# A retention-style attention layer of a fused kernel: GroupNorm of the next image, the rotation of k and the ScalarE copies placed at other steps of the loop

## The chip, the cores and the metric

The kernel runs on one core of a Trainium2 chip, as one program of one launch. The metric is the device time of an execution in microseconds (us), lower is better. Three executions of the kernel before took 2419.6 to 2424.6 us, with a median of 2422.8 us.

## What is computed

The reference has two layers; the change touches the first alone. For 8 images of 1024 tokens and 256 channels, layer 0 computes (cut from the reference; H = 8 heads of 32):

```python
x = x + _L0_conv_ref(_gn(x), ...)              # _gn: GroupNorm of 32 groups of 8 channels, over all tokens
q = (xf @ Wq.T) ; k = (xf @ Wk.T * SCALING) ; vr = (xf @ Wv.T)      # per head
qr = theta_shift(q, sin_q, cos_q) ; kr = theta_shift(k, sin_k, cos_k)
qk = jnp.einsum('bhqd,bhkd->bhqk', qr, kr) * mask[None]
den = jnp.clip(jnp.abs(qk).sum(-1, keepdims=True), 1.0, 50000.0)
out = jnp.einsum('bhqk,bhkd->bhqd', qk / den, vr).transpose(0, 2, 1, 3)
out = (out - mu) / jnp.sqrt(var + LN_EPS) * ln_g + ln_b             # per head
out = jax.nn.gelu(out.reshape(B, L, H * HD), approximate=False) @ Wo.T
```

Layer 1 (causal attention and eight experts on the result) follows, and takes the span after about 960 us.

## The kernel before

Layer 0 is written as 32 **phases** P, four for each image b = P // 4, with p = P % 4. A phase handles one group of four heads and one half of the queries (512 tokens). It has eight **steps** kt = 0 to 7, one for each 128 keys; S = 8 P + kt counts them through. Each engine has its own program, a loop over S (GpSimd: over P), written out by hand. An engine runs its instructions in the order written, and semaphores hold one engine until another has done.

What one step does:

- TensorE (PE): `scores(S + 1)`, 12 matmuls into both score banks, after VectorE is through with both of them (`prod_ready`); then the step's side tasks (`side_tasks`, in two parts); then `weighted(S)` (the product with v) and, in some steps, `sums` (row sums of the absolute values).
- VectorE (DVE): `products(S, 0)` and `products(S, 1)` (scores times mask, line L573), after `scores(S)`; then its side work of that step.
- ScalarE (ACT): `absolute(S, 0)` and `absolute(S, 1)` (L766) with side work between and behind them.
- GpSimd (POOL): adds pairs of absolute values, rotates q and k (`rotate`, `rotated`), subtracts for the low halves (`low`), scales the heads.

Side work of a phase, with its step before the change:

- q of the next phase: projected by PE at kt 0, copied by ACT at kt 1 (`take`, L744), shuffled by DVE at kt 1 (`shuffle`, L563), rotated by POOL, its high half taken by ACT at kt 2 (`high`, L749).
- k for the next pair of phases: projected by PE at kt 3, copied by ACT at kt 4 between the two absolutes (`take`, L744, tile `t1k`), shuffled by DVE at kt 5, rotated by POOL. Phases 0 to 29 have it (`has_kv`).
- v: projected at kt 5, copied by ACT at kt 6.
- The phase before: `take_num` (ACT, kt 0), `take_den` (ACT, kt 2), `squares` and `take_heads` (ACT, kt 2 and 3), `clip_den` and `variance` (DVE, kt 3), `transpose_z` (PE, kt 7).
- The image before: `out_proj` (PE, kt 4) and `add_residual` (DVE, kt 6). Image 0 (P = 0 to 3) has no image before it; P = 30 has two of each.
- GroupNorm of the next image b + 1: `statistics` (four pieces) at p = 0; `aggregate`; then, at p = 1 (`has_gn`, 7 phases): `group_sums` on PE (gn1), five small DVE instructions in `group_mean` (L626 to L632), `group_sums` again (gn2), one in `group_var` (L636), two on POOL in `group_rstd`; then `normalise` on ACT (four instructions of 128x512, L788), two at the end of p = 1 and two in p = 2.

q, k, v, gn1, gn2 and dT share one PSUM bank (`pA`). `a_tasks` is their order; a task waits in `a_free` until the one before it in that list has been read out of the bank.

Of the kernel before, what the change touches and what calls it, by code (L numbers as in the profile page):

```python
# [14 lines left out]
ACT = mybir.ActivationFunctionType  # L15
# [69 lines left out]
def layer0(nc, ctx, banks, at, after, x, xT, wqT, wkT, wvT, woT, lng, lnb, window, rowscale, cosT, sinT, avg8, ident, x1):  # L85
# [23 lines left out]
    def has_gn(P):  # L109
        return P % 4 == 1 and P // 4 + 1 < B  # L110
# [33 lines left out]
    b_tasks = []  # L144
    for P in range(PHASES):
        a_tasks += [("q", P)] if has_q(P) else []
        a_tasks += [("gn1", P)] if has_gn(P) else []
        a_tasks += [("dT", P - 1)] if P else []
        a_tasks += [("k", P)] if has_kv(P) else []
        a_tasks += [("gn2", P)] if has_gn(P) else []  # L150
        a_tasks += [("v", P)] if has_kv(P) else []
        b_tasks += [("nT", P - 1)] if P else []
        b_tasks += [("o", *o) for o in outs(P)]
        b_tasks += [("zT", P - 1)] if P else []
# [104 lines left out]
    def sync(sp):  # L259
        for n in range(4):  # L260
            k, cut = n // 2, slice(QC * (n % 2), QC * (n % 2) + QC)
            sp.dma_start(raw[:, k, cut], xT[0, 128 * k:128 * k + 128, cut]).then_inc(raw_in[n], 16)
        for dst, src in ((avg[:], avg8), (wk[:], wkT.rearrange("(k p) n -> p k n", p=128)),
                         (wv[:], wvT.rearrange("(k p) n -> p k n", p=128)),
                         (wq[:], wqT.rearrange("(k p) n -> p k n", p=128))):
            sp.dma_start(dst, src).then_inc(weights_in, 16)
        for dst, src in ((sin_sb[:], sinT), (cos_sb[:], cosT), (scales[:], rowscale)):
            sp.dma_start(dst, src).then_inc(tables_in, 16)
        for dst, src in ((win[:, 0:H // 2], window[:, 0:H // 2]), (idn[:], ident),
                         (lngb[:, 0:1], lng), (lngb[:, 1:2], lnb),  # L270
                         (wo[:], woT.rearrange("(k p) n -> p k n", p=128))):
            sp.dma_start(dst, src).then_inc(consts, 16)

        sp.wait_ge(first_hi, K0 + 1)
        sp.dma_start(win[:, H // 2:H], window[:, H // 2:H]).then_inc(window_in, 16)

        def load_x(b, c, half):

            if b or c:
                sp.wait_ge(xo_out[half], 16 * (2 * b + c))  # L280
            t0 = QC * c + 256 * half
            sp.dma_start(xo[half][:], x[b, t0:t0 + 256, :].rearrange("(t p) e -> p t e", p=128)).then_inc(xo_in[half], 16)

        def store_x(b, c, half):
            sp.wait_ge(o_added, o_order[b, c, half] + 1)
            t0 = QC * c + 256 * half
            sp.dma_start(x1[b, t0:t0 + 256, :].rearrange("(t p) e -> p t e", p=128), xo[half][:]).then_inc(xo_out[half], 16)

        for P in range(PHASES):
            b, p = P // 4, P % 4  # L290
            if P == 0:
                sp.wait_ge(first_xn, 4)
                sp.dma_start(raw[:], xT[1].rearrange("(k p) t -> p k t", p=128)).then_inc(x_in, 16)
            if p == 3 and b + 2 < B:
                sp.wait_ge(xn_ready, 4 * (b + 1))
                sp.dma_start(raw[:], xT[b + 2].rearrange("(k p) t -> p k t", p=128)).then_inc(x_in, 16)
            if P == PHASES - 4:
                sp.wait_ge(xn_ready, 4 * (B - 1))
                after.load_first(sp)
            if P == PHASES - 2:  # L300
                sp.wait_ge(prod_ready, 2 * KT * P)
                after.load_weights(sp)
            if p == 1 and b > 0:
                load_x(b - 1, 1, 0)
            if p == 2 and b > 0:
                load_x(b - 1, 1, 1)
            if p == 3:
                load_x(b, 0, 0)
            for o in outs(P):
                store_x(*o)  # L310
            if p == 3:
                load_x(b, 0, 1)

        def tail():
            for half in range(2):
                store_x(B - 1, 0, half)
                load_x(B - 1, 1, half)
            for half in range(2):
                store_x(B - 1, 1, half)

        r.sync_tail = tail

    def tensor(pe):
# [165 lines left out]
        def side_tasks(P, kt, part):  # L489
# [11 lines left out]
            if kt == 3 and has_kv(P):  # L501
                if part == 0:
                    a_free(("k", P))
                    if G >= 2:
                        pe.wait_ge(xn_ready, 4 * (G // 2) - 2 + 2 * half)
                project(wk, G % 2, half, (part,))
            if kt == 1 and part == 1 and has_gn(P):
                a_free(("gn1", P))
                group_sums(mv[:, :, 0], agg_done, b + 2)
            if kt == 4 and outs(P):  # L510
                out_proj(*outs(P)[0], (part,))
            if kt == 4 and part == 1 and has_gn(P):
                a_free(("gn2", P))
                group_sums(gvar[:], gvar_ready, b + 2)
            if kt == 5 and len(outs(P)) == 2:
# [41 lines left out]
    def vector(dve):  # L557
# [53 lines left out]
                    dve.wait_ge(raw_in[n], 16)  # L611
                nc.vector.bn_stats(stats[:, k, s, :], raw[:, k, 512 * s:512 * s + 512]).then_inc(stats_done, 1)

        def statistics_at(b):
            return (0, 2, 4, 7) if b > 0 else (4, 5, 6, 7)

        def aggregate(b):
            dve.wait_ge(stats_done, 4 * (b + 1))
            dve.sem_inc(waited, 1)
# [72 lines left out]
        for S in range(KT * PHASES):  # L692
            P, kt = S // KT, S % KT
            b, p = P // 4, P % 4
            stats_next = b + 1 < B
            if S == 2 * KT:
                dve.wait_ge(window_in, 16)
            products(S, 0)
            products(S, 1)
            if kt == 1 and has_q(P):  # L700
                shuffle(prep_q(P))
            if kt == 2 and has_gn(P):
                group_mean(b + 1, a_order["gn1", P])
            if kt == 3 and P > 0:
                clip_den(P - 1)
                variance(P - 1)
            if kt == 5 and has_kv(P):
                shuffle(prep_k(P))
            if kt == 5 and has_gn(P):
                group_var(b + 1, a_order["gn2", P])  # L710
            if kt == 5 and len(outs(P)) == 2:
                add_residual(*outs(P)[0])
            if kt == 6 and outs(P):
                add_residual(*outs(P)[-1])
            if kt in statistics_at(b) and p == 0 and stats_next:
                statistics(b + 1, (statistics_at(b).index(kt),))
            if kt == 0 and p == 1 and stats_next:
                aggregate(b + 1)
            after.early_vector(dve, PHASES - P, kt)
        last = PHASES - 1  # L720
# [16 lines left out]
    def scalar(act):  # L737
# [42 lines left out]
        def take_heads(P):  # L780
            nc.scalar.activation(tA[:].rearrange("p t c -> p (t c)"), pB[:], ACT.Copy).then_inc(heads_taken, 1)

        def normalise(b, half):

            act.wait_ge(grstd_ready, 2 * (b + 1))
            cut = slice(QC * half, QC * half + QC)
            for k in range(2):
                nc.scalar.activation(xn[:, k, cut], raw[:, k, cut], ACT.Identity, bias=gshift[:, k:k + 1],  # L788
                                     scale=grstd[:, k:k + 1]).then_inc(xn_ready, 1)

        def gelu(P):
            g, c = P // 2 % 2, P % 2
# [24 lines left out]
        for S in range(KT * PHASES):  # L817
            P, kt = S // KT, S % KT
            b, p = P // 4, P % 4
            if kt == 3 and P > 0:  # L820
                take_heads(P - 1)
            absolute(S, 0)
            if kt == 0 and P > 0:
                take_num(P - 1)
            if kt == 1 and has_q(P):
                take(prep_q(P), a_order["q", P], 1.0)
            if kt == 2 and P > 0:
                take_den(P - 1)
            if kt == 4 and has_kv(P):
                take(prep_k(P), a_order["k", P], SCALING)  # L830
            if kt == 6 and has_kv(P):
                v_take(a_order["v", P], (P // 2 + 1) % 2, P % 2)
            absolute(S, 1)
            if kt == 0 and P > 1:
                gelu(P - 2)
            if kt == 1 and P > 0 and has_kv(P - 1):
                high(prep_k(P - 1))
            if kt == 2 and P > 0:
                squares(P - 1)
            if kt == 2 and has_q(P):  # L840
                high(prep_q(P))
            if kt == 7 and p == 1 and b + 1 < B:
                normalise(b + 1, 0)
            if kt == 5 and p == 2 and b + 1 < B:
                normalise(b + 1, 1)
            after.early_scalar(act, PHASES - P, kt)
        last = PHASES - 1
        take_num(last)
# [12 lines left out]
    def gpsimd(pool):  # L861
# [77 lines left out]
        for P in range(PHASES):  # L939
# [10 lines left out]
            if P > 0:  # L950
                scale_heads(P - 1)
            pair(P, 4)
            if has_gn(P):
                group_rstd(P // 4 + 1)
            if has_kv(P):
                rotate(prep_k(P), P % 2)
                rotated(prep_k(P))
            after.early_gpsimd(pool, PHASES - P)
        scale_heads(PHASES - 1)

# [1346 lines left out]
```

## Time and profile before

| | value |
|---|---|
| median of three executions | 2422.8 us |
| profiled execution, its time / its span | 2422.8 us / 2421.0 us |
| PE busy / DVE busy | 2350.1 us / 1752.1 us |
| ACT busy / POOL busy | 1477.0 us / 1055.2 us |
| layer 0 / layer 1 | about the first 960 us / the rest |

The page is read from its busy times and slices to the chain that ended last. Since layer 0 repeats nearly the same 29.3 us phase 32 times, the trace is best read there: one phase in order of time on each engine, with the idle time ahead of each instruction and what ended it.

### The profile page before, as it was taken

What the parts mean: (1) busy time and instruction counts of PE and PEld (TensorE: products, weight loads), DVE (VectorE), ACT (ScalarE), POOL (GpSimd) and SP (SyncE); (2) the same over time, 40 slices, a digit from 0 to 9 for tenths busy, and PEclk for the clock granted to TensorE, in tenths of its full rate; (3) what the DMA queues carried; (4) which work ended last, traced back from release to release, by engine and by line L of the source; (5) the groups of instructions that cost most, each with busy time, mean ns of one, the idle gap of its engine ahead of it and who ended that gap; (6) DMA issues with size and microseconds to landing.
All of it is one profiled execution on the core that took longest, in us unless ns stands there. A gap on an engine that the chain in (4) does not pass through costs nothing.

```text
span 2421.0 us, 38654 instructions
## 1 busy us (share of the span) xinstructions
PE 2350.1 (97%) x14870; PEld 1616.7 (67%) x14870; DVE 1752.1 (72%) x2704; ACT 1477.0 (61%) x2123; POOL 1055.2 (44%) x766
## 2 busy tenths in 40 slices
PE   8999999999999998999999899999999999999999
PEld 3334444444444443899899778888888888888887
DVE  6777777777777777677766666777777766677775
ACT  4777777777777777466565455555555555555554
POOL 4898898888898987133332101111111111001110
PEclk9999999999999999999999999999999999999999
DMA  6434444444444443254345310000000000000000
GB/s 238 97 79 105 88 111 95 110 88 110 94 111 88 92 106 91 73 92 93 67 100 79 84 53 27 27 27 27 27 27 27 27 27 27 27 27 9 18 27 18
DMA packets 89270, 165.73 MB, mean 68 GB/s; under 512 B 21488, under 2 KB 62840, under 8 KB 80768
## 3 DMA queue, kind: packets, MB, share of 16 engines
q1 hardware_dynamic: 80016, 97.21, 15.2%
q0 software_dynamic: 9072, 66.06, 13.5%
q8 instruction: 118, 1.93, 0.3%
q14 instruction: 64, 0.52, 0.1%
HBM read 71.93 MB, written 25.26 MB: 40 GB/s over the span
## 4 chain that ended last, share of the span: by engine, by line
PE 92%; DVE 4%; issue 2%; ACT 1%; POOL 0%; another core or an unknown queue 0%; DVEq 0%; ACTq 0%
PE scores L429 10%; PE scores L1760 10%; PE scores L1762 10%; PE scores L1761 10%; PE pairC L442 9%; PE pairD L358 5%; PE pairC L461 4%; PE pairD L367 3%; PE pairD L407 3%; PE pairC L1760 2%; DVE l_prod L573 2%; PE pairC L1762 2%; PE pairC L1761 2%; PE pairD L1760 2%; PE pairD L1762 2%; PE pairD L1761 2%
## 5 line engine op out<-in xcount | busy, mean ns | idle before, releaser
L573 DVE TENSOR_TENSOR l_prod<-scores,l_window 128x1024 f32<-128x1024 f32 x512 | 603.1, 1220 | 201.5 <-PE scores L429 194.8
L766 ACT ACTIVATE l_absp<-l_prod 128x1024 f32<-128x1024 f32 x512 | 527.3, 1052 | 167.0 <-DVE l_prod L573 100.6
L2150 POOL TENSOR_TENSOR e_xnorm<-e_res,e_scale 128x1024 f32<-128x1024 f32 x16 | 39.0, 2435 | 775.8 <-DMA e_res<-t2T_scratch 775.8
L1919 ACT ACTIVATE e_r<-scores,e_bn,e_rs 128x512 f32<-128x512 f32 x256 | 197.9, 779 | 275.1 <-PE scores L1762 275.0
L895 POOL TENSOR_TENSOR l_absp<-l_absp,l_absp 128x1024 f32<-128x1024 f32 x126 | 298.6, 2394 | 9.5 <-ACT l_absp L766 9.5
L2026 DVE CAST e_h1hi<-e_r 128x512 fp32r<-128x512 f32 x256 | 147.8, 577 | 209.4 <-ACT e_r L1919 209.3
L1929 ACT ACTIVATE e_r<-scores,e_bn,e_rs 128x512 f32<-128x512 f32 x250 | 194.7, 781 | 136.9 <-PE scores L1762 135.6
L442 PE MATMUL pairC<-l_prod,l_v 128*32 128x512 f32 x2048 | 272.7, 605 | 0.0
L2053 DVE TENSOR_TENSOR e_r<-e_r,e_wbc 128x512 f32<-128x512 f32 x250 | 170.9, 691 | 84.7 <-ACT e_r L1929 84.7
L429 PEld LDWEIGHTS scores<-l_qhi,l_khi 32*128 32x128 f32 x1024 | 49.4, 181 | 268.0 <-DVE l_prod L573 207.2
L2028 DVE TENSOR_TENSOR e_h1lo<-e_r,e_h1hi 128x512 fp32r<-128x512 f32 x256 | 208.4, 814 | 8.8
L1760 PE MATMUL scores<-e_h1hi,e_whi 128*128 128x512 f32 x512 | 200.7, 392 | 3.7 <-DVE e_h1lo L2028 3.7
L1938 ACT ACTIVATE e_h2hi<-e_r 128x512 fp32r<-128x512 f32 x250 | 154.9, 628 | 80.5 <-DVE e_r L2053 79.4
L1762 PE MATMUL scores<-e_h1hi,e_wlo 128*128 128x512 f32 x512 | 200.2, 391 | 0.0
L1761 PE MATMUL scores<-e_h1lo,e_whi 128*128 128x512 f32 x512 | 200.1, 391 | 0.0
L1760 PE MATMUL scores<-e_xhi,e_whi 128*128 128x512 f32 x512 | 199.5, 390 | 0.0
L1761 PE MATMUL scores<-e_xlo,e_whi 128*128 128x512 f32 x512 | 199.2, 389 | 0.0
L1762 PE MATMUL scores<-e_xhi,e_wlo 128*128 128x512 f32 x512 | 199.2, 389 | 0.0
L2058 DVE TENSOR_TENSOR e_h2lo<-e_r,e_h2hi 128x512 fp32r<-128x512 f32 x250 | 168.0, 688 | 10.6 <-ACT e_h2hi L1938 3.0
L429 PE MATMUL scores<-l_qhi,l_khi 32*128 32x512 f32 x1024 | 129.3, 493 | 47.7 <-DVE l_prod L573 46.5
L461 PE MATMUL pairC<-l_absp,l_ones 128*32 128x512 f32 x1040 | 129.1, 592 | 0.0
L1760 PEld LDWEIGHTS scores<-e_h1hi,e_whi 128*128 128x128 f32 x512 | 96.6, 189 | 25.2 <-issue 4.8
(265 smaller groups left out, 5215.1 us busy)
## 6 DMA issues: line engine op xcount, KB each, us to landing
l_absp<-l_absp POOLq DMA_DIRECT2D x63, 1024.0 KB, 7.1
l_xo<-in_x SPq DMA_DIRECT2D x32, 256.0 KB, 2.7
x_scratch<-l_xo SPq DMA_DIRECT2D x32, 256.0 KB, 2.1
l_xa<-x_scratch SPq DMA_DIRECT2D x8, 1024.0 KB, 8.4
l_xr<-x_scratch SPq DMA_DIRECT2D x8, 1024.0 KB, 5.5
t2T_scratch<-l_xt SPq DMA_DIRECT2D x8, 1024.0 KB, 14.4
e_scale<-rows_scratch SPq DMA_DIRECT2D x16, 512.0 KB, 4.1
e_res<-t2T_scratch SPq DMA_DIRECT2D x16, 512.0 KB, 5.0
```

The costliest lines, as they stand in the source:

```text
L429: mm = nc.tensor.matmul(sc[h // 2][:, h % 2, :], k[g][rows, 128 * kt:128 * kt + 128], q[c][rows, :], start=(n == 0), stop=(n == 2))
L442: mm = nc.tensor.matmul(num[32 * h:32 * h + 32, :], vsb[P // 2 % 2][:, kt, 32 * h:32 * h + 32], prod[2 * (S % 2) + h // 2][:, h % 2, :], s ...
L461: mm = nc.tensor.matmul(den[32 * h:32 * h + 32, :], ones[:], absp[steps[-1] % ABS][h // 2][:, h % 2, :], start=first, stop=(n + 1 == units ...
L573: nc.vector.tensor_tensor(prod[2 * (S % 2) + j][:], sc[j][:], win[:, 4 * g + 2 * j:4 * g + 2 * j + 2, w0:w0 + QC], ALU.mult).then_inc(prod ...
L766: nc.scalar.activation(absp[S % ABS][j][:], prod[2 * (S % 2) + j][:], ACT.Abs).then_inc(abs_ready, 1)
L895: nc.gpsimd.tensor_tensor(absp[(S + 1) % ABS][j][:], absp[(S + 1) % ABS][j][:], absp[S % ABS][j][:], ALU.add).then_inc(pair_added, 1)
L1760: nc.tensor.matmul(o, x[0], y[0], start=start, stop=False, skip_group_check=True)
L1761: nc.tensor.matmul(o, x[0], y[1], start=False, stop=False, skip_group_check=True)
L1762: return nc.tensor.matmul(o, x[1], y[0], start=False, stop=stop, skip_group_check=True)
L1919: nc.scalar.activation(r1[:, m, :], p1[m], ACT.Relu, bias=bn_[0][1][:, m, n:n + 1], scale=rs[0][:, m, n:n + 1]).then_inc(r1_ready, 1)
L1929: nc.scalar.activation(r2(b, u)[:, m, :], p2[m], ACT.Relu, bias=bn_[1][1][:, m, n:n + 1], scale=rs[1][:, m, n:n + 1]).then_inc(r2_ready, 1)
L2028: nc.vector.tensor_tensor(h1lo[u % 2][:, m, :], r1[:, m, :], h1hi[u % 2][:, m, :].bitcast(F32), ALU.subtract).then_inc(lo1_ready, 1)
```

## The change

It moves work of layer 0 between steps and joins four instructions into two; nothing else is changed.

- `a_tasks`: gn1 comes after k and gn2 after v (before: gn1 after q, gn2 after k).
- PE: gn1 at kt 4, before `out_proj` (was kt 1); gn2 at kt 7, behind `transpose_z` (was kt 4).
- DVE: `group_mean` at kt 4 (was 2), `shuffle` of k at kt 4, behind it (was 5), `add_residual` at kt 5 (was 6), `group_var` at kt 7 (was 5); `statistics` at kt 5, 6, 7 and 0 of the next phase (was 0, 2, 4, 7), `aggregate` at kt 2 (was 0).
- ACT: `take_num` and `take_den` ahead of `absolute(S, 0)` in their steps; `take_heads` at the end of kt 2 instead of the start of kt 3; `normalise` as two instructions of 128x1024 at kt 1 and kt 2 of p = 2.
- POOL: `group_rstd` behind the rotation of k.
- SP: the next image is loaded at p = 0 of this one (was p = 3 of the one before).

```diff
         a_tasks += [("q", P)] if has_q(P) else []
-        a_tasks += [("gn1", P)] if has_gn(P) else []
         a_tasks += [("dT", P - 1)] if P else []
         a_tasks += [("k", P)] if has_kv(P) else []
+        a_tasks += [("gn1", P)] if has_gn(P) else []
+        a_tasks += [("v", P)] if has_kv(P) else []
         a_tasks += [("gn2", P)] if has_gn(P) else []
-        a_tasks += [("v", P)] if has_kv(P) else []
...
-            if P == 0:
-                sp.wait_ge(first_xn, 4)
-                sp.dma_start(raw[:], xT[1].rearrange("(k p) t -> p k t", p=128)).then_inc(x_in, 16)
-            if p == 3 and b + 2 < B:
-                sp.wait_ge(xn_ready, 4 * (b + 1))
-                sp.dma_start(raw[:], xT[b + 2].rearrange("(k p) t -> p k t", p=128)).then_inc(x_in, 16)
+            if p == 0 and b + 1 < B:
+                if b == 0:
+                    sp.wait_ge(first_xn, 4)
+                else:
+                    sp.wait_ge(xn_ready, 2 * b)
+                sp.dma_start(raw[:], xT[b + 1].rearrange("(k p) t -> p k t", p=128)).then_inc(x_in, 16)
...
-                        pe.wait_ge(xn_ready, 4 * (G // 2) - 2 + 2 * half)
+                        pe.wait_ge(xn_ready, 2 * (G // 2))
                 project(wk, G % 2, half, (part,))
-            if kt == 1 and part == 1 and has_gn(P):
+            if kt == 4 and part == 0 and has_gn(P):
                 a_free(("gn1", P))
                 group_sums(mv[:, :, 0], agg_done, b + 2)
             if kt == 4 and outs(P):
                 out_proj(*outs(P)[0], (part,))
-            if kt == 4 and part == 1 and has_gn(P):
+            if kt == 7 and part == 1 and has_gn(P):
                 a_free(("gn2", P))
                 group_sums(gvar[:], gvar_ready, b + 2)
...
-            if kt == 2 and has_gn(P):
-                group_mean(b + 1, a_order["gn1", P])
             if kt == 3 and P > 0:
                 clip_den(P - 1)
                 variance(P - 1)
-            if kt == 5 and has_kv(P):
+            if kt == 4 and has_gn(P):
+                group_mean(b + 1, a_order["gn1", P])
+            if kt == 4 and has_kv(P):
                 shuffle(prep_k(P))
-            if kt == 5 and has_gn(P):
+            if kt == 5 and outs(P):
+                add_residual(*outs(P)[0])
+            if kt == 6 and len(outs(P)) == 2:
+                add_residual(*outs(P)[1])
+            if kt == 7 and has_gn(P):
                 group_var(b + 1, a_order["gn2", P])
-            if kt == 5 and len(outs(P)) == 2:
-                add_residual(*outs(P)[0])
-            if kt == 6 and outs(P):
-                add_residual(*outs(P)[-1])
-            if kt in statistics_at(b) and p == 0 and stats_next:
-                statistics(b + 1, (statistics_at(b).index(kt),))
+            if kt in (5, 6, 7) and p == 0 and stats_next:
+                statistics(b + 1, (kt - 5,))
             if kt == 0 and p == 1 and stats_next:
+                statistics(b + 1, (3,))
+            if kt == 2 and p == 1 and stats_next:
                 aggregate(b + 1)
...
-        def normalise(b, half):
+        def normalise(b, k):
...
-            cut = slice(QC * half, QC * half + QC)
-            for k in range(2):
-                nc.scalar.activation(xn[:, k, cut], raw[:, k, cut], ACT.Identity, bias=gshift[:, k:k + 1],
-                                     scale=grstd[:, k:k + 1]).then_inc(xn_ready, 1)
+            nc.scalar.activation(xn[:, k, :], raw[:, k, :], ACT.Identity, bias=gshift[:, k:k + 1],
+                                 scale=grstd[:, k:k + 1]).then_inc(xn_ready, 1)
...
-            if kt == 3 and P > 0:
-                take_heads(P - 1)
-            absolute(S, 0)
             if kt == 0 and P > 0:
                 take_num(P - 1)
+            if kt == 2 and P > 0:
+                take_den(P - 1)
+            absolute(S, 0)
             if kt == 1 and has_q(P):
                 take(prep_q(P), a_order["q", P], 1.0)
-            if kt == 2 and P > 0:
-                take_den(P - 1)
+            if kt == 2 and p == 2 and b + 1 < B:
+                normalise(b + 1, 1)
...
+            if kt == 1 and p == 2 and b + 1 < B:
+                normalise(b + 1, 0)
             if kt == 2 and P > 0:
                 squares(P - 1)
             if kt == 2 and has_q(P):
                 high(prep_q(P))
-            if kt == 7 and p == 1 and b + 1 < B:
-                normalise(b + 1, 0)
-            if kt == 5 and p == 2 and b + 1 < B:
-                normalise(b + 1, 1)
+            if kt == 2 and P > 0:
+                take_heads(P - 1)
...
             pair(P, 4)
-            if has_gn(P):
-                group_rstd(P // 4 + 1)
             if has_kv(P):
                 rotate(prep_k(P), P % 2)
                 rotated(prep_k(P))
+            if has_gn(P):
+                group_rstd(P // 4 + 1)
```

## Rows read from the trace of the kernel before

**Rows 1.** Stretches: us, busy PE, PEld, DVE, ACT, POOL, clock, DMA share, GB/s

```profile
146.00:907.00 761.00, 735.93 (x6150) 320.75 (x6152) 583.75 (x696) 565.47 (x699) 680.50 (x506) 1.00 0.44 99
```

**Rows 2.** Waits, 30 to 950 us: engine line <- releaser: total, times, longest

```profile
PEld scores L429 <- DVE l_prod L573: 201.0, 202, 2.6
DVE l_t L563 <- ACT l_t L744: 19.9, 31, 1.9
```

**Rows 3.** DVE in order of time, phase 5 (p = 1): start, us, [idle before]

```profile
174.98 2.35 DVE L573 TENSOR_TENSOR l_prod<-scores,l_window 128x1024 f32<-128x1024 f32 x2 [0.66 <-PE scores L429]
...
181.37 0.01 DVE L563 LOAD_MASK_SELECT l_t<-l_t  x1 [0.59 <-ACT l_t L744]
...
182.23 2.36 DVE L573 TENSOR_TENSOR l_prod<-scores,l_window 128x1024 f32<-128x1024 f32 x2
184.50 0.15 DVE L626 TENSOR_SCALAR l_gneg<-pairD 128x2 f32<-128x2 f32 x1
...
185.02 0.16 DVE L632 TENSOR_TENSOR l_gvar<-l_mv,pairD 128x2 f32<-128x2 f32 x1
185.68 2.35 DVE L573 TENSOR_TENSOR l_prod<-scores,l_window 128x1024 f32<-128x1024 f32 x2 [0.50 <-PE scores L429]
...
189.11 2.35 DVE L573 TENSOR_TENSOR l_prod<-scores,l_window 128x1024 f32<-128x1024 f32 x2 [0.18 <-PE scores L429]
192.92 2.36 DVE L573 TENSOR_TENSOR l_prod<-scores,l_window 128x1024 f32<-128x1024 f32 x2 [1.45 <-PE scores L429]
...
196.85 2.35 DVE L573 TENSOR_TENSOR l_prod<-scores,l_window 128x1024 f32<-128x1024 f32 x2 [0.87 <-PE scores L429]
```

**Rows 4.** PE in order of time, phase 5 and the start of phase 6

```profile
175.45 1.06 PE L442 MATMUL pairC<-l_prod,l_v 128*32 128x512 f32 x8
...
192.79 1.99 PE L407 MATMUL pairD<-l_wo,l_z 128*128 128x256 f32 x8
194.63 0.28 PE L374 MATMUL pairD<-l_gvar,l_avg 128*128 128x2 f32 x2
194.84 1.07 PE L442 MATMUL pairC<-l_prod,l_v 128*32 128x512 f32 x8
...
204.22 0.65 PE L396 MATMUL pairD<-l_ident,l_tA 128*128 128x128 f32 x4
```

**Rows 5.** ACT in order of time, the same phase

```profile
176.24 1.06 ACT L766 ACTIVATE l_absp<-l_prod 128x1024 f32<-128x1024 f32 x1 [0.94 <-DVE l_prod L573]
177.21 0.58 ACT L770 ACTIVATE l_tA<-pairC 128x512 f32<-128x512 f32 x1
...
179.68 1.06 ACT L766 ACTIVATE l_absp<-l_prod 128x1024 f32<-128x1024 f32 x1 [0.28 <-DVE l_prod L573]
180.64 0.58 ACT L744 ACTIVATE l_t<-pairD 128x512 f32<-128x512 f32 x1
...
188.86 0.63 ACT L749 ACTIVATE l_qhi<-l_t 128x512 fp32r<-128x512 f32 x1 [2.03 <-POOL l_t L877]
...
192.71 0.58 ACT L744 ACTIVATE l_t1k<-pairD 128x512 f32<-128x512 f32 x1
```

**Rows 6.** ACT, the last phase with a copy of k (phase 29)

```profile
896.30 0.58 ACT L744 ACTIVATE l_t1k<-pairD 128x512 f32<-128x512 f32 x1
```

**Rows 7.** DVE in order of time, that phase: kt 5

```profile
896.50 2.36 DVE L573 TENSOR_TENSOR l_prod<-scores,l_window 128x1024 f32<-128x1024 f32 x2 [1.46 <-PE scores L429]
```

**Rows 8.** DVE, phase 3 (image 0, no `out_proj`): kt 5 and kt 6

```profile
134.70 2.35 DVE L573 TENSOR_TENSOR l_prod<-scores,l_window 128x1024 f32<-128x1024 f32 x2 [1.46 <-PE scores L429]
...
138.15 2.36 DVE L573 TENSOR_TENSOR l_prod<-scores,l_window 128x1024 f32<-128x1024 f32 x2 [0.42 <-PE scores L429]
```

**Rows 9.** ACT, phase 3: the copy of k

```profile
134.49 0.58 ACT L744 ACTIVATE l_t1k<-pairD 128x512 f32<-128x512 f32 x1
```

**Rows 10.** ACT, 0 to 960 us by groups: count, busy, mean ns, idle before

```profile
L788 ACT ACTIVATE l_xn<-l_raw,l_gshift,l_grstd 128x512 f32<-128x512 f32 x28 | 21.1, 799 | 0.0
```

**Rows 11.** DVE, `statistics` by its tile: ns min/median/max, first and last start

```profile
L612 DVE BATCH_NORM_STATS2 l_stats<-l_raw x32: 667/683/695, 3.5 to 760.0; 128x6 f32<-128x512 f32 x32
```

More of the change, by code:

```diff
@@ L290, in sync @@
             b, p = P // 4, P % 4
-            if P == 0:
-                sp.wait_ge(first_xn, 4)
-                sp.dma_start(raw[:], xT[1].rearrange("(k p) t -> p k t", p=128)).then_inc(x_in, 16)
-            if p == 3 and b + 2 < B:
-                sp.wait_ge(xn_ready, 4 * (b + 1))
-                sp.dma_start(raw[:], xT[b + 2].rearrange("(k p) t -> p k t", p=128)).then_inc(x_in, 16)
+            if p == 0 and b + 1 < B:
[4 more added lines that the diff above has]
+                sp.dma_start(raw[:], xT[b + 1].rearrange("(k p) t -> p k t", p=128)).then_inc(x_in, 16)
             if P == PHASES - 4:
-                sp.wait_ge(xn_ready, 4 * (B - 1))
+                sp.wait_ge(xn_ready, 2 * (B - 1))
                 after.load_first(sp)
@@ L612, in statistics @@
                 nc.vector.bn_stats(stats[:, k, s, :], raw[:, k, 512 * s:512 * s + 512]).then_inc(stats_done, 1)
-        def statistics_at(b):
-            return (0, 2, 4, 7) if b > 0 else (4, 5, 6, 7)
         def aggregate(b):
```

## The prediction

> **What bounds the kernel now.** I read four views in turn. The first is the table of stretches: in layer 0 PE is busy for 735.9 of 761 us [rows 1], so it looks like a kernel bound by PE alone, in which small work of DVE and ACT costs nothing. The second, the waits, says otherwise: PE waits 202 times for `products`, 201 us in total [rows 2]. The reason is in the program: `scores(S + 1)` can't begin before both products of S have left the banks, and the products of S + 1 can't begin before those scores. So the third view is DVE in order of time, where the start of each step's first product gives the length of a step.
>
> Two kinds of step are seen there. From 185.68 to 189.11 us is 3.43 us: 2.35 us of products, and 1.08 us until the next scores are there [rows 3]. This is the floor, set by the loop of PE and DVE. From 189.11 to 192.92 is 3.81 us [rows 3]: here PE is behind, as a projection lies between the scores of two steps. The fourth view, PE, shows the same for the next step: `out_proj` 1.99, gn2 0.28 and `weighted` 1.07 us [rows 4], step 3.93 us [rows 3]. A whole phase, from 174.98 to 204.34 us (PE's `transpose_z` at 204.22 stands next to it [rows 4]), takes 29.36 us.
>
> Hence the rule by which I price the edits. DVE side work lies between the last product of a step and the arrival of the next scores, in a gap of 1.08 us (a floor step) or about 1.45 us (a PE step, the idle 1.45 in its row [rows 3]). What ends within the gap is free. What ends later moves every later step, and only a following PE step gives part of it back: 3.81 or 3.83 less 3.43, some 0.4 us.
>
> **The change, part by part.**
>
> **Shuffle of k, kt 5 to kt 4.** DVE runs in order, so this wait stands ahead of the products of kt 5, and behind these PE waits for the next scores. It needs ACT's copy of k. That copy ends late: in phase 5 at 192.71 + 0.58 = 193.29 us [rows 5], 0.37 us after the products of kt 5 have begun at 192.92 [rows 3]. Before, the shuffle came 2.3 us later and never saw this. Why the copy is late: ACT stood idle 2.03 us for POOL's rotated q until 188.86 [rows 5], then has `take_heads` and three absolutes ahead of the copy. No edit shortens that chain. The shuffle of q at kt 1 is the model for what follows: copy ends 180.64 + 0.58 = 181.22 [rows 5], shuffle begins 181.37, next products begin 182.23 [rows 3], 1.01 us from the end of the copy to the products. So kt 5 would begin at 193.29 + 1.01 = 194.30 instead of 192.92: 1.38 us late. Kt 6 then comes a floor step later, at 197.73, where PE alone (without gn2) would have been at 196.75: 0.98 us lost in the phase. The last phase that copies k agrees: copy ends 896.88 [rows 6], products began 896.50 [rows 7], so 1.39 us late. In phases 0 to 3 there is no `out_proj`, kt 5 to 6 is a floor step already (134.70 to 138.15 [rows 8]), and all is lost: copy ends 135.07 [rows 9], 1.38 us. Phase 0 has nothing of the phase before it on ACT, and I price it at nothing.
> Sum: the 20 phases from 4 to 29 without GroupNorm work (4, 6, 7, 8, 10, ..., 28, 29) at 1.0 = 20 us; phases 2 and 3 at 1.4 to 1.5 = 2.9 us.
> Bounds: nothing, if the copy came in time, and 1.4 us × 22 if PE gives nothing back.
>
> **gn1 and `group_mean` to kt 4** (7 phases, p = 1). gn1 waits for the bank, that is for the same copy of k. The release to PE, weight load and matmul until DVE can begin I take at 0.5 us (the matmul alone is 0.28 [rows 4]). `group_mean` takes 184.50 to 185.18, 0.68 us [rows 3]. It stands ahead of the shuffle, so the start of kt 5 is 193.29 + 0.5 + 0.68 + 0.86 (181.37 to 182.23) = 195.33 us, 2.4 us late; PE's `out_proj` is behind gn1, but done by then. Kt 6 at 198.76 instead of 196.85: 1.9 us. Six phases at 1.9 and phase 1, where nothing is given back, at 2.4 = 13.8 us. At kt 2 its 0.68 us lay inside a gap of over 1 us, so nothing is gained by taking it from there.
>
> **gn2 and `group_var` to kt 7.** PE does gn2 after the scores of the next step and after `transpose_z` (204.22, 0.65 us [rows 4]). `group_var` waits for it on DVE, ahead of the products. 204.22 + 0.65 + 0.23 for gn2 + 0.1 for the small instruction and about 0.1 of latency is 205.3 instead of 204.34 [rows 3]: 1.0 us, and a floor step follows. 7 × 1.0 = 7.0 us; bounds 0.5 and 1.5 each. The 0.1 us of PE in kt 4 (3.93 against 3.83) is in the figures above.
>
> **`take_num` and `take_den` first.** `take_num` needs the end of `weighted(7)`, 175.45 + 1.06 = 176.51 [rows 4], while `absolute` could begin at 176.24 [rows 5]. ACT begins its kt 0 work about 0.34 us later, and has 0.28 us of idle ahead of 179.68 [rows 5] to make up for it: 0 to 0.1 us on the copy of q, which DVE already waits for (19.9 us in 31 times [rows 2]). 30 × 0.04 = 1.2 us; bounds 0 and 30 × 0.34 = 10 us. `take_den` first delays ACT by one absolute, which the 2.03 us of idle before 188.86 [rows 5] takes up. It lets no one start earlier who waits now.
>
> **`normalise` in two.** Four at 0.80 us [rows 10] become two of twice the width, between 0.8 and 1.6 us each; I take 1.25. With `take_den` first the second one just fills the same idle; at worst `variance` and so kt 4 of that phase come 0.5 us later, but the copy of k that kt 5 now waits for doesn't, so nothing adds up. 0 us; at most 7 × 0.5 = 3.5.
>
> The Trainium skill, *Perfetto Trace Analysis*, "Optimizing Scalar/DVE Operations", says that each ScalarE instruction has a fixed data-access cost of about 93 ns on SBUF, so fewer and larger ones are better. By that page the joining alone would save 7 × 2 × 0.093 = 1.3 us of ACT. ACT idles ahead of the copy of q high anyway [rows 5], so the sum has none of it.
>
> **Statistics, residual, POOL, SP.** A piece of `statistics` is 0.68 us [rows 11]; at kt 5 of p = 0 it stands behind `add_residual` (about as long), 1.3 us in a gap that is now 1.08: 6 × 0.1 to 0.25 = 0.6 us. The other places have one such piece each, before and after: nothing. `group_rstd` behind the rotation is the same work in the same stretch of POOL, and its input is there by then. The load of x comes a phase later, but its reader five steps later still; each transfer is one of many, with DMA at 0.44 of its time [rows 1]. Nothing for each; if the load did make `statistics` wait, it would be seen at kt 5 of p = 0.
>
> **Sum.** 20.0 + 2.9 + 13.8 + 7.0 + 1.2 + 0.6 = 45.5 us more. The profiled execution took 2422.8 us (span 2421.0), the same as the median of the three. 2422.8 + 45.5 = 2468.3, so **2468 us**. Layer 1 stays as it is.
>
> **Rivals.**
> (A) *The copy of k is in time.* Some edit on ACT or the longer phase lets it end before the products of kt 4 do, at 191.46 [rows 3], 1.83 us earlier. Then the 22 phases cost nothing, gn1 makes kt 5 2.0 us late (192.92 + 0.5 + 0.68 + 0.86 = 194.96), of which PE gives 0.5 back, and gn2 costs 1.0: 7 × 2.5 + 0.5 for phase 1 + 1.8 for q and statistics = 20 us, 2443 us. Against it: the copy hangs on POOL's rotated q, which hangs on the high half of k at kt 1, tied to the start of kt 1. 7 in 100.
> (B) *ACT falls further behind.* `take_num` first costs the whole 0.34 us in 30 phases and the normalise 0.5 in 7: 10 - 1.2 + 3.5 = 12 us more, 2480 us. For it: the shuffle of q has no slack. Against it: the 0.28 us of idle. 15 in 100.
> (C) *No change.* PE bounds all, and its work is the same. The Trainium skill, *Perfetto Trace Analysis*, "Identifying the Most-Contended Engine", tells to optimise the engine of highest occupancy first; by that PE at 97% would be the only one that counts. By rows the mechanism would be that PE's own matmuls in a phase, 735.9 of 761 us [rows 1], hide DVE's waits: 2423 us. Against it: the 201 us of PE waiting for products [rows 2] and a floor step that is longer than its PE work. 3 in 100.
> (D) *Faster.* The q copy would come earlier, so that the 0.59 us for which DVE waits at kt 1 [rows 3] goes, in a step where PE isn't the later one. It would decide from 0.2 us per phase on, if all the above were hidden; at most 0.28 us of ACT's idle [rows 5] × 30 = 8 us: 2415 us. But PE's projection of q ends that step at the same moment. 3 in 100.
>
> **How the numbers follow.** The forecast has 72 in 100. Its own range: the k term by ± 5 (where the copy ends differs by 0.2 us from phase to phase, and what PE gives back), GroupNorm ± 5, q + 4: 2455 to 2480. To hold 8 in 10 with part of (B) I take 2450 to 2484. A measurement tells 0.2% (about 5 us) from no change; below that counts as the same. Faster 0.03, same 0.04, slower 0.93.
>
> **What the profile after would show.** If right: DVE's shuffle of k waits for ACT's copy about 1.9 us (end of the products of kt 4 to end of the copy) in 22 phases and `group_mean` for gn1 in 7; step 4 to 5 of 5.1 to 5.2 us instead of 3.81, 6.2 in p = 1; step 5 to 6 of 3.43 instead of 3.83; step 7 to 0 in p = 1 of 4.6 instead of 3.61; all others as before. A phase of 30.3 us instead of 29.3, and of 32.3 at p = 1 (1.0 of it between kt 7 and kt 0). It would be wrong if the copy of k ends earlier in its phase, or if a following step gives back more than 0.4 us.

## The result

| | before | after |
|---|---|---|
| median, 4 executions each | 2422.26 us | 2464.47 us (2462.41 to 2467.99) |
| ratio | | 1.0176, 95% interval 1.0158 to 1.0194 |
| profiled execution, time / span | 2422.8 / 2421.0 us | 2467.6 / 2465.8 us |
| PE busy | 2350.1 us | 2364.1 us |
| DVE busy / ACT busy | 1752.1 / 1477.0 us | 1751.0 / 1471.6 us |

The kernel became 42 us slower, against 45.5 forecast; 2464.47 us lies inside the forecast range of 2450 to 2484 us. DVE and ACT have no more work than before, so the loss is waiting, and some matmul time. The chain of waits says on whom (the page of the kernel after, its chain that ended last, then its waits between 30 and 990 us; a row is: who waited, for whom, total us, times, longest):

```profile
PE 87%; DVE 5%; issue 3%; ACT 3%; POOL 2%; DVEq 0%; ACTq 0%; POOLq 0%
```

```profile
PEld scores L429 <- DVE l_prod L573: 227.5, 198, 3.7
DVE l_t2k L563 <- ACT l_t1k L743: 42.2, 23, 2.2
DVE l_t L563 <- ACT l_t L743: 20.7, 31, 2.1
DVE l_gneg L623 <- PE pairD L374: 16.2, 7, 2.3
DVE l_dmean L633 <- PE pairD L374: 13.7, 7, 2.0
```

Three rows are new. The shuffle of k (`l_t2k`) waits 23 times for ACT's copy, 1.83 us each; `group_mean` (`l_gneg`) waits 7 times, 2.3 us; `group_var` (`l_dmean`) 7 times, 1.96 us. The shuffle of q is as before ([rows 2]: 19.9 us). PE's waits for products grew from 201.0 us [rows 2] to 227.5.

DVE in order of time, phase 5 of the kernel after, kt 4 to kt 0 of the next phase, is to be compared with [rows 3]:

```profile
203.18 2.35 DVE L573 TENSOR_TENSOR l_prod<-scores,l_window 128x1024 f32<-128x1024 f32 x2 [0.19 <-PE scores L429]
207.83 0.16 DVE L623 TENSOR_SCALAR l_gneg<-pairD 128x2 f32<-128x2 f32 x1 [2.30 <-PE pairD L374]
...
208.36 0.16 DVE L629 TENSOR_TENSOR l_gvar<-l_mv,pairD 128x2 f32<-128x2 f32 x1
208.49 0.01 DVE L563 LOAD_MASK_SELECT l_t2k<-l_t1k  x1
208.51 0.73 DVE L563 STREAM_SHUFFLE l_t2k<-l_t1k 128x512 f32<-128x512 f32 x1
209.14 2.34 DVE L573 TENSOR_TENSOR l_prod<-scores,l_window 128x1024 f32<-128x1024 f32 x2
...
212.55 2.35 DVE L573 TENSOR_TENSOR l_prod<-scores,l_window 128x1024 f32<-128x1024 f32 x2 [0.48 <-PE scores L429]
216.44 2.36 DVE L573 TENSOR_TENSOR l_prod<-scores,l_window 128x1024 f32<-128x1024 f32 x2 [1.53 <-PE scores L429]
220.75 0.16 DVE L633 TENSOR_SCALAR l_dmean<-pairD 128x2 f32<-128x2 f32 x1 [1.96 <-PE pairD L374]
220.86 2.36 DVE L573 TENSOR_TENSOR l_prod<-scores,l_window 128x1024 f32<-128x1024 f32 x2
```

Look at the row at 209.14: it has no idle ahead of the products, where the row at 192.92 in [rows 3] had 1.45 us of it, ended by PE. DVE has become the one that is waited for. Step 4 to 5 is 5.96 us (was 3.81), 5 to 6 is 3.41 (3.93), 7 to 0 is 4.42 (3.61). The reason, ACT in the same phase, against [rows 5]:

```profile
202.92 0.63 ACT L748 ACTIVATE l_qhi<-l_t 128x512 fp32r<-128x512 f32 x1 [1.18 <-POOL l_t L874]
...
206.78 0.58 ACT L743 ACTIVATE l_t1k<-pairD 128x512 f32<-128x512 f32 x1
```

The copy of k ends at 207.36, 4.18 us after kt 4 began; before it was 193.29 less 189.11, the same 4.18 us.

In a phase without GroupNorm work (phase 4) the shuffle follows the copy alone:

```profile
173.23 2.36 DVE L573 TENSOR_TENSOR l_prod<-scores,l_window 128x1024 f32<-128x1024 f32 x2 [0.27 <-PE scores L429]
177.49 0.01 DVE L563 LOAD_MASK_SELECT l_t2k<-l_t1k  x1 [1.90 <-ACT l_t1k L743]
177.51 0.74 DVE L563 STREAM_SHUFFLE l_t2k<-l_t1k 128x512 f32<-128x512 f32 x1
178.15 2.33 DVE L573 TENSOR_TENSOR l_prod<-scores,l_window 128x1024 f32<-128x1024 f32 x2
```

**Where the time went, by phases.** From the starts of the products I take the length of the phases, in us. Image 0 (phases 0 to 3) and phase 30 stand apart, since something else happens there:

```
                         phases 0-3   phases 4-29   phase 30   phase 31 up to the products of kt 7
before                     116.9        762.2         31.4       24.8
after                      129.9        791.6         33.0       24.8
```

Of the 44.8 us between the two spans, 29.5 are in phases 4 to 29: 6 phases with GroupNorm work went from 29.36 to 31.80 us (2.44 each), the 20 others from 29.3 to 30.04 (0.74 each). Another 13.0 are in phases 0 to 3, and 1.7 in phase 30. Phases 0 to 3 hold matmuls at half speed. PE in phase 1 after the change, and the stretch from 84 to 89 us (us, busy PE, PEld, DVE, ACT, POOL, granted clock, DMA share, GB/s):

```profile
83.49 0.80 PE L429 MATMUL scores<-l_qhi,l_khi 32*128 32x512 f32 x4 [2.74 <-DVE l_prod L573]
...
85.07 3.78 PE L367 MATMUL pairD<-l_wv,l_xn 128*128 128x128 f32 x16
```

```profile
84.00:89.00 5.00, 5.00 (x32) 4.02 (x28) 2.36 (x2) 1.69 (x3) 5.00 (x4) 0.50 0.13 26
```

The granted clock is 0.50 there, that is 1.2 instead of 2.4 GHz, after PE stood idle 2.74 us ahead of the scores. The projection of v took 3.78 us; at full clock it takes 2.05.

### The profile page after: what moved, and what is told of

Same layout as the page of the kernel before. It is cut to its first block, busy times and chain, and to the rows that moved or that the text cites. A ratio compares the mean times of both kernels' runs of the same rounds, so it can differ in the third digit from the quotient of the medians.

```text
span 2465.8 us, 38640 instructions
## 1 busy us (share of the span) xinstructions
PE 2364.1 (96%) x14870; PEld 1623.2 (66%) x14870; DVE 1751.0 (71%) x2704; ACT 1471.6 (60%) x2109; POOL 1054.6 (43%) x766
## 4 chain that ended last, share of the span: by engine, by line
PE 87%; DVE 5%; issue 3%; ACT 3%; POOL 2%; DVEq 0%; ACTq 0%; POOLq 0%
PE scores L1757 9%; PE scores L1758 9%; PE scores L1759 9%; PE scores L429 9%; PE pairC L442 8%; PE pairD L358 4%; PE pairC L461 4%; DVE l_prod L573 3%; PE pairD L367 3%; PE pairD L407 2%; PE pairC L1757 2%; PE pairC L1758 2%; PE pairC L1759 2%; PE pairD L1757 2%; PE pairD L1758 2%
```

## The experiments

Each was run against the kernel before on its chip. The sums by phases stand together behind the last of them.

**1. The shuffle of k alone moved.** The kernel before with:

```diff
+            if kt == 4 and has_kv(P):
+                shuffle(prep_k(P))
...
-            if kt == 5 and has_kv(P):
-                shuffle(prep_k(P))
```

> The kernel before with one edit: DVE's shuffle of k at kt 4 instead of kt 5. Theory (DVE then waits for ACT's late copy of k): kt 5 starts 4.95 us after kt 4 instead of 3.81 in phases 1 to 29, about 0.7 us lost per phase from 4 on, 1.2 us in 1 to 3, so 22 us and up to 5 more if the clock falls in phases 1 to 3: 2444 to 2450 us. Rival 1 (GroupNorm's two new waits are the loss): 2423 to 2427 us. Rival 2 (the ScalarE order is the loss): 2423 us.

2459.55 us, ratio 1.0146 (1.0128 to 1.0164). The mechanism is there: the shuffle waits 57.6 us in 30 times for the copy, and step 4 to 5 is 4.93 to 5.03 us, except where something else stands behind the shuffle. Both rivals fall: the GroupNorm and the ACT order are those of before. But the size is above my range. One part is in the profile, DVE in phase 4:

```profile
172.27 0.01 DVE L563 LOAD_MASK_SELECT l_t2k<-l_t1k  x1 [1.94 <-ACT l_t1k L744]
172.29 0.74 DVE L563 STREAM_SHUFFLE l_t2k<-l_t1k 128x512 f32<-128x512 f32 x1
172.93 0.68 DVE L612 BATCH_NORM_STATS2 l_stats<-l_raw 128x6 f32<-128x512 f32 x1
173.52 2.34 DVE L573 TENSOR_TENSOR l_prod<-scores,l_window 128x1024 f32<-128x1024 f32 x2
```

The statistics of kt 4, which this kernel keeps from before, now stand behind the late shuffle and make kt 5 another 0.6 us late in six phases (5.5 us instead of 4.95). Phases 4 to 29 take 22.6 us more, where the whole change takes 29.5. The other part is 8.7 us in phases 0 to 3. Phases 1 and 3 have 1.15 us each of it, from the shuffle; most of the rest is in phases 0 and 2, where the clock fell (it was 0.79 from 28 to 36 us, 0.93 from 36 to 60 us and 0.85 from 108 to 116 us, and phase 0 has steps of 5.48 and 5.46 us).

**2. The shuffle of k alone moved back.** The changed kernel with:

```diff
-            if kt == 4 and has_kv(P):
-                shuffle(prep_k(P))
+            if kt == 5 and has_kv(P):
+                shuffle(prep_k(P))
             if kt == 5 and outs(P):
```

> The changed kernel with DVE's shuffle of k back at kt 5. Theory: only GroupNorm's waits are left, about 1.0 us at kt 4 and 0.8 us at kt 7 in six phases and 2.3 us in phase 1, together 13 us, 2433 to 2438 us; steps 4 to 5 of 3.81 us outside p = 1. Rival 1 (GroupNorm is the loss): 2455 to 2465 us. Rival 2 (the ScalarE order is the loss): 2455 to 2465 us.

2437.96 us, ratio 1.0056 (1.0040 to 1.0072). Phases 4 to 29 take 773.2 us: 11.0 more than before, 18.4 less than after. Outside p = 1 the phases have their old length (29.3 us). The shuffle waits no more; GroupNorm's two waits are those of the kernel after (waits between 30 and 990 us):

```profile
DVE l_gneg L623 <- PE pairD L374: 16.3, 7, 2.3
DVE l_dmean L633 <- PE pairD L374: 13.6, 7, 2.0
```

So the move of the shuffle costs 18 us there in the company of the other edits, and GroupNorm 11.

**3. Neither the shuffle nor GroupNorm.** As 2, and with gn1, gn2, `group_mean` (kt 2), `group_var` (kt 5) and `aggregate` (kt 0) back, and `statistics` at kt 4 to 7 (the edits of `group_mean` and `group_var`, and the lines that `statistics` and `aggregate` leave, are not printed):

```diff
         a_tasks += [("q", P)] if has_q(P) else []
+        a_tasks += [("gn1", P)] if has_gn(P) else []
         a_tasks += [("dT", P - 1)] if P else []
         a_tasks += [("k", P)] if has_kv(P) else []
-        a_tasks += [("gn1", P)] if has_gn(P) else []
-        a_tasks += [("v", P)] if has_kv(P) else []
         a_tasks += [("gn2", P)] if has_gn(P) else []
+        a_tasks += [("v", P)] if has_kv(P) else []
...
-            if kt == 4 and part == 0 and has_gn(P):
+            if kt == 1 and part == 1 and has_gn(P):
...
-            if kt == 7 and part == 1 and has_gn(P):
+            if kt == 4 and part == 1 and has_gn(P):
...
+            if kt in (4, 5, 6, 7) and p == 0 and stats_next:
+                statistics(b + 1, (kt - 4,))
             if kt == 0 and p == 1 and stats_next:
+                aggregate(b + 1)
```

> The changed kernel with the shuffle of k, gn1, group_mean, gn2, group_var and the statistics back near their old steps (statistics at kt 4 to 7). Left of the change: take_num and take_den first, take_heads, normalise in two, the residual a step earlier, group_rstd behind the rotation, the load of x. Theory: these cost nothing, 2421 to 2426 us. Rival 2 (the ScalarE order costs, 0.34 us in 30 phases): 2432 us or more.

2425.38 us, ratio 1.0003 (0.9993 to 1.0012), and phases 4 to 29 take 762.2 us, as before. What this kernel has of the change costs nothing and brings nothing. The new places of `statistics` and `aggregate` are not in it, but they are in experiment 2, where the phases outside p = 1 kept their 29.3 us. Rival (B) of the prediction, ACT falling behind, has its answer here.

**4. gn2 alone moved.** As 3, with gn2 and `group_var` at kt 7 and v ahead of gn2 in `a_tasks`:

```diff
-            if kt == 4 and part == 1 and has_gn(P):
+            if kt == 7 and part == 1 and has_gn(P):
                 a_free(("gn2", P))
...
-            if kt == 5 and has_gn(P):
+            if kt == 7 and has_gn(P):
                 group_var(b + 1, a_order["gn2", P])
```

> As rest_alone, with gn2 and group_var at kt 7 as in the changed kernel, and nothing else moved. Theory (group_var waits behind transpose_z with the next scores already there): step 7 to 0 of 4.4 instead of 3.6 us in seven phases, 5.6 us, less 0.1 us where gn2 leaves kt 4: 2429 to 2432 us. Rival (gn2's wait is hidden by POOL or PE and only gn1 costs): 2424 to 2426 us.

2429.21 us, ratio 1.0021 (1.0011 to 1.0030). DVE at the end of phase 5:

```profile
200.51 2.35 DVE L573 TENSOR_TENSOR l_prod<-scores,l_window 128x1024 f32<-128x1024 f32 x2 [1.54 <-PE scores L429]
204.81 0.16 DVE L633 TENSOR_SCALAR l_dmean<-pairD 128x2 f32<-128x2 f32 x1 [1.95 <-PE pairD L374]
204.92 2.36 DVE L573 TENSOR_TENSOR l_prod<-scores,l_window 128x1024 f32<-128x1024 f32 x2
```

Step 7 to 0 at p = 1 is 4.41 us instead of 3.61, step 5 to 6 is 3.82 instead of 3.93, and phases 4 to 29 take 4.1 us more than before. Of GroupNorm's 11.0 us this leaves 6.9 for gn1 and `group_mean` in six phases, 1.15 each when the shuffle isn't behind them.

**5. The copy of k earlier.** The changed kernel with ACT's copy ahead of the first absolute of kt 4:

```diff
+            if kt == 4 and has_kv(P):
+                take(prep_k(P), a_order["k", P], SCALING)
             absolute(S, 0)
...
-            if kt == 4 and has_kv(P):
-                take(prep_k(P), a_order["k", P], SCALING)
```

> The changed kernel with ACT's copy of k ahead of the first absolute of kt 4 instead of behind it, so that it ends 0.95 us earlier. Theory (the lateness of the copy is the price): step 4 to 5 falls from 4.95 to 4.0 us, PE's out_proj then sets kt 6, and only GroupNorm's part is left: 2432 to 2438 us. Rival (the place of the shuffle costs by itself, through a shared port or POOL being slowed): 2460 us or more.

2439.01 us, ratio 1.0062 (1.0041 to 1.0083), 1 us above the expected range; the profiled execution was the slowest of the four, 2444.99 us, with three falls of the clock in phases 0, 1 and 3. DVE in phase 7 of this kernel:

```profile
259.43 2.35 DVE L573 TENSOR_TENSOR l_prod<-scores,l_window 128x1024 f32<-128x1024 f32 x2 [0.19 <-PE scores L429]
262.83 0.01 DVE L563 LOAD_MASK_SELECT l_t2k<-l_t1k  x1 [1.05 <-ACT l_t1k L743]
262.85 0.75 DVE L563 STREAM_SHUFFLE l_t2k<-l_t1k 128x512 f32<-128x512 f32 x1
263.49 2.35 DVE L573 TENSOR_TENSOR l_prod<-scores,l_window 128x1024 f32<-128x1024 f32 x2
...
267.05 2.36 DVE L573 TENSOR_TENSOR l_prod<-scores,l_window 128x1024 f32<-128x1024 f32 x2 [0.62 <-PE scores L429]
```

The shuffle is still at kt 4 and still waits, 1.05 us instead of 1.9. Kt 5 comes after 4.06 us, 0.25 late, and kt 6 after another 3.56, so that both steps together take 7.62 us, as before (3.82 + 3.81): PE's `out_proj` gives the quarter back, as its 0.62 us at 267.05 shows. Phases 4 to 29 take 773.5 us, as in experiment 2, though here the shuffle stays moved. So it isn't the place of the shuffle that costs, but the lateness of the copy: 0.95 us earlier is enough, since the following step gives back what is left.

**6, 7. Matmuls in PE's idle stretch of phases 1 to 3.** The changed kernel with matmuls that nobody reads, of 128x256 into bank B, in the place of the missing `out_proj`; eight in the first (`range(4)` in each of two parts), four in the second (`range(2)`):

```diff
+            if kt == 4 and 1 <= P <= 3:
+                if part == 0:
+                    pe.wait_ge(heads_taken, P)
+                for g in range(4):
+                    nc.tensor.matmul(pB[:, 256 * part:256 * part + 256], idn[:], wo[:, g % 2, :], start=True, stop=True)
```

> The changed kernel with eight matmuls of 128x256 that nobody reads on PE at kt 4 of phases 1 to 3, in the place where the later phases have out_proj. Theory (PE's idle of 2.6 to 2.8 us there lets the granted clock fall to 0.5 in phases 1 and 3, and the v projection takes 3.78 instead of 2.05 us): clock 1.0 in phases 1 to 3, steps 5 to 6 and 6 to 7 of 3.43 and 3.9 us, phases 1 and 3 shorter by 2.5 us each, 4 to 5 us in all: 2460 us. Rival (the longer steps come from the transfers at that time or from a wait): phases 1 to 3 stay as long or grow, 2464 us or more.

> The changed kernel with four matmuls of 128x256 instead of eight on PE at kt 4 of phases 1 to 3. Theory (the clock falls because of PE's idle stretch there, and eight were more work than the idle stretch holds): clock 1.0 in phases 1 to 3, and step 5 to 6 back at 3.43 instead of 4.2 us, so phases 1 to 3 take 93 us against 98 in the changed kernel and 95 with eight. Rival (eight were needed, or the clock is indifferent to them): 95 us or more.

2461.85 us (ratio 1.0147, 1.0127 to 1.0166) and 2461.05 us (1.0151, 1.0135 to 1.0167). With eight, phases 1 and 3 are 1.8 and 1.9 us shorter than in the kernel after (2.5 each were expected) and phase 2 is 0.8 us longer: step 5 to 6 grew to 4.17 to 4.38 us, as PE had more work than idle time. With four, PE in phase 1, and 84 to 89 us again:

```profile
79.93 1.97 PE L516 MATMUL pairD<-l_wo,l_ident 128*128 128x256 f32 x8
...
83.81 0.50 PE L429 MATMUL scores<-l_qhi,l_khi 32*128 32x512 f32 x4 [0.92 <-DVE l_prod L578]
...
84.72 2.05 PE L367 MATMUL pairD<-l_wv,l_xn 128*128 128x128 f32 x16
```

```profile
84.00:89.00 5.00, 5.00 (x52) 2.98 (x53) 2.64 (x3) 3.34 (x4) 5.00 (x3) 1.00 0.15 30
```

PE idles 0.92 us instead of 2.74, the clock is 1.00 and the projection 2.05 us long. Phases 1 to 3 took 98.0 us in the kernel after, 95.1 with eight, 92.7 with four, where 93 was expected. But the changed kernel without any filler, traced once more (experiment 8), took 94.2 us there, as its clock fell in phase 1 alone. So 3.8 of the 5.3 us between 98.0 and 92.7 are no more than two executions of one kernel differ by. The medians say no more: 2.75 us between this kernel and the changed one run beside it, with ranges that overlap (2458.5 to 2462.2, and 2459.4 to 2467.9).

**8, 9. Both kernels once more, unchanged.**

> The changed kernel once more, unchanged. Theory: steps from phase 4 to 29 repeat to 0.1 us; what the first four phases and phase 30 lose to the clock differs from execution to execution, so phase 0 may take 29.1 or 31.9 us. Rival (the loss in phase 0 and phase 30 belongs to the change): 31.9 and 33.0 us again.

> The kernel before once more, unchanged. Theory: phases 4 to 29 take 762.2 us again; phase 0 and phase 30 may show the fallen clock here too, with 31.9 and 33.0 us, since their edits cost nothing. Rival (that loss belongs to the change): 29.05 and 31.4 us again.

After: 2463.80 us (ratio 1.0163, 1.0144 to 1.0182). Before: 2424.75 us. Phases 4 to 29 repeat to 0.3 us in both. The rest does not: phase 0 of the changed kernel took 29.04 instead of 31.9 us, and in the kernel before phase 0 took 30.7 instead of 29.05 us (up to 31.9 was held possible) and phase 30 took 32.96 instead of 31.4. Two stretches of the kernel before, the first from the trace shown ahead of the prediction, the second from this repeat:

```profile
925.00:934.00 9.00, 8.84 (x62) 5.70 (x64) 6.15 (x16) 5.86 (x7) 8.47 (x8) 1.00 0.66 146
```

```profile
924.00:934.00 10.00, 8.26 (x51) 4.93 (x47) 6.22 (x15) 7.18 (x9) 8.17 (x8) 0.83 0.64 136
```

The same program was granted 1.00 and 0.83 of the clock in the same place. So the loss in phase 30 doesn't belong to the change. The loss in phase 0 isn't tied to it either, as both kernels have traces with and without one. Its size leaves a doubt: in five of the eight traces with the change's order in phase 0, kt 1 to 2 takes 5.95 to 6.13 us and kt 0 to 1 takes 4.20; in the three with the old order kt 1 to 2 takes 3.81, 5.46 and 5.48 us, and kt 0 to 1 takes 3.5. Whether the change makes the longer fall likelier isn't shown.

**The sums, by phases, in us:**

```
                     phases 0-3   4-29    30
before                 116.9      762.2   31.4
before_again           118.5      762.3   33.0
rest_alone             119.9      762.2   33.0
gn2_alone              117.1      766.3   33.0
k_shuffle_back         120.1      773.2   31.4
k_copy_first           126.5      773.5   31.4
k_shuffle_alone        125.6      784.8   31.3
filler                 127.0      791.7   33.0
filler_half            124.7      792.0   31.3
after_again            123.3      791.9   33.0
after                  129.9      791.6   33.0
```

No version beats the kernel before: the best of them, rest_alone, is the same within its interval.

## Why the prediction was right, and where its terms were off

**The mechanism held.** DVE's in-order shuffle of k before ACT's late copy, and GroupNorm's waits before the next products, are the loss in phases 4 to 29 (experiments 2 to 5). The copy ends 4.18 us into kt 4 in both kernels, so "no edit shortens that chain" was right. The wait for the copy was forecast at 1.9 us in 22 phases; it is 1.83 in 23.

**The sum came out near by luck.** 45.5 us were forecast, 42.2 measured. But the forecast's mechanism gives only about 34: 20 × 0.74 + 6 × 2.44 in phases 4 to 29, 2.95 in phase 1 (31.87 with four fillers, where no step is long by the clock, against 28.92) and 0.7 + 1.2 in phases 2 and 3 (after_again, likewise: 30.79 and 30.03 against 30.07 and 28.87), together 34.3. The profiled execution has about 10 us more than that, 44.8 in all; nearly all of it is the clock: 2.9 in phase 0, 2.5 in phase 1, 2.8 in phase 3, 1.7 in phase 30, each against the same phase in a trace in which the clock stayed up. The prediction had no term for the clock; that its other terms were 11 us too large made up for it.

- *The k term*, 20.0 us forecast, 14.8 measured (0.74 a phase instead of 1.0; step 4 to 5 is 4.95 us, where 5.1 to 5.2 was forecast). The step at fault is "next products begin 182.23, 1.01 us from the end of the copy". I read 181.37 to 182.23, 0.86 us, as the time of a shuffle. It was PE's: its `scores` arrived just then. Where the scores are already there, the products follow 0.66 us after the shuffle's start (177.49 to 178.15). That is 0.2 us in each of 29 phases, and it is in the gn1 term too. A row without idle time doesn't say that the engine alone set its start.
- *gn1 and `group_mean`*, 1.9 forecast at p = 1; in step 4 to 5 and 5 to 6 together 9.37 us against 7.74, so 1.63. From the end of the copy to `group_mean` 0.47 us were needed, with 0.5 forecast.
- *gn2 and `group_var`*, 1.0 forecast, 0.8 measured (4.42 less 3.61, experiment 4 the same). I added whole durations of matmuls which overlap: gn2 began 0.49 us after `transpose_z` did, not 0.65.
- *`statistics` at kt 5 of p = 0*, 0.6 forecast: step 5 to 6 is 3.45 us there against 3.42 in the other phases, so about 0.2 us in all six, and the step behind it is shorter by as much.
- *`take_num` first*, 1.2 forecast: step 1 to 2 stayed at 3.81, so nothing. *`normalise`*: two of 1.23 us (1.25 assumed). `variance` waits 0.5 us for `squares` in six phases, 3.0 us in all, and step 3 to 4 grew from 3.52 to 3.76 at p = 2, but 4 to 5 is 4.71 there instead of 4.95: nothing adds up, as forecast.
- *The joined `normalise`* by the Trainium skill, *Perfetto Trace Analysis*, "Optimizing Scalar/DVE Operations": ACT is busy with it for 17.2 us (14 of 1.232 us) instead of 21.1 us (28 of 0.799 [rows 10]), 3.9 us less, in the direction of the page and more than the 1.3 us estimated from it. The page ties a gain to an engine that is saturated. ACT is busy 60% of the span here, and the kernel gained nothing by it.
- *Phase 2*, priced at a loss of 1.4 to 1.5 us, lost 0.7: step 1 to 2 there fell from 4.96 to 4.34 us. Experiment 4 has the same 4.35 us and experiment 3 has 4.95, so it comes with gn2 at kt 7. In that step ACT loads its table for the first `gelu` (1.28 us). The load begins 0.02 us after the products of kt 1 in the kernel after and 0.63 us after them in the kernel before: while DVE waits at kt 7, PE does `weighted(7)`, and `take_num`, which needs it, comes 0.84 us after the products of kt 0 in experiment 4 instead of 1.54 us in experiment 3. So the late gn2 gives 0.6 us back once, which the prediction did not see.

**The rivals.** (A), the copy in time, falls with the 23 waits of 1.83 us; even experiment 5, with the copy 0.95 us earlier, still has a wait of 1.05 us. (B) and (D) fall with experiment 3. (C), no change since PE bounds all, falls with the waits of PE for products. The Trainium skill, *Perfetto Trace Analysis*, "Identifying the Most-Contended Engine", on which (C) leans, also says that for TensorE the matmul busy share is no good measure of how close it is to its limit. So the 97% supports (C) less than the prediction makes of it.

**Left open.** That PE's idle stretch causes the fall of the clock in phases 1 and 3 is supported by experiments 6 and 7, in one execution each, but not shown: phase 3 kept its clock in experiment 8 without fillers. Phase 2 has an idle stretch of 2.80 us and kept its clock, and phase 0 of the kernel before idles 2.63 us at kt 1 with the clock at 1.00 in one trace and 0.79 from 28 to 36 us in another. Shorter stretches were followed by a fall too. In phase 30 PE idles 1.74 or 1.75 us in every trace, and the clock fell in six of the eleven. In phase 1 of experiment 2 it idled 2.09 us, and the clock was 0.50 from 81 to 84 us. PE in phase 3 of experiment 5, and 147 to 150 us:

```profile
145.31 0.51 PE L429 MATMUL scores<-l_qhi,l_khi 32*128 32x512 f32 x4 [1.71 <-DVE l_prod L573]
...
146.22 3.35 PE L367 MATMUL pairD<-l_wv,l_xn 128*128 128x128 f32 x16
```

```profile
147.00:150.00 3.00, 3.00 (x17) 2.48 (x19) 1.69 (x2) 1.45 (x2) 3.00 (x2) 0.50 0.44 87
```

So such a stretch makes a fall possible, not certain, and its length alone doesn't decide. Why it falls in one execution and not in another wasn't tried.

## What to carry to other kernels

Before an instruction with a wait is moved ahead on an in-order engine, compare the end of what it waits for, in time, and the moved instruction's own time, with the start of what stands behind it. Here the copy ended 0.37 us after that start, the shuffle and its way to the next products took another 0.66 us or more, and the products came about 1.1 us late. Price a late start by a row in which nothing else was late, not by one in which another engine arrived at the same moment. A sum that agrees with the measured time should still be checked stretch by stretch: here the waits came to 34 us instead of 45.5, and a term for the clock was missing.

## What the runs showed of the hardware

Idle stretches of PE of 1.7 to 2.8 us were followed by a granted clock of 0.50 (1.2 GHz) for some us in some executions and not in others. The projection of v then took up to 3.78 instead of 2.05 us. The Trainium skill, *TensorE: Matmul & The Clock Gate*, "HAM oscillation — how this bites in real kernels", tells that idle gaps of PE bring the slow clock back. The traces agree in part: in phase 1 the clock fell in all three traces with 2.74 us of idle at kt 4 to 5 and stayed at 1.00 in experiment 7 with 0.92 us, but phase 2 of the kernel after idled 2.80 us and kept its clock. In the four executions of after_again the mean granted clock was 0.996, 0.994, 0.993 and 0.991, and their times 2459.4, 2462.1, 2465.5 and 2467.9 us, in that order: the longer the execution, the lower its clock.
